# Routing of the last expert layer split by sequence, with filler matmuls and a seven-bank gather

**Trace summary.** One profiled execution on the slowest core, in us unless ns is written; L12 is line 12 of the kernel. 1 busy time (PEld: TensorE's weight loads), 2 busy tenths in 40 slices (PEclk: granted clock), 3 DMA queues, 4 the chain that ended last, 5 costly groups with the idle time before them and its releaser, 6 DMA issues.

```text
span 476.9 us, 10149 instructions
## 1 busy us (share of the span) xinstructions
PE 437.4 (92%) x3526; PEld 313.5 (66%) x3526; DVE 265.0 (56%) x885; ACT 264.1 (55%) x673; POOL 129.1 (27%) x170
## 2 busy tenths in 40 slices
PE   5999998799999999999989799999977889999994
PEld 3766665556656665566979576766643458889983
DVE  1357645665555628575475547475635935455542
ACT  2268875466575737464253677688752364444441
POOL 4000012887878757970130100110000000000000
PEclk9999999899999999999999899999997999999999
DMA  8920000100101030000000000000000003333320
GB/s 266 357 86 2 1 1 18 33 19 19 34 18 33 18 108 2 1 0 1 2 0 1 2 3 2 2 1 2 1 3 0 1 2 116 113 113 108 101 86 22
DMA packets 15228, 20.23 MB, mean 42 GB/s; under 512 B 2163, under 2 KB 14027, under 8 KB 14931
## 3 DMA queue, kind: packets, MB, share of 16 engines
q1 hardware_dynamic: 14147, 19.18, 12.9%
q10 hardware_dynamic: 1040, 0.52, 0.4%
HBM read 19.43 MB, written 0.26 MB: 41 GB/s over the span
## 4 chain that ended last, share of the span: by engine, by line
PE 77%; DVE 8%; ACT 6%; POOL 4%; issue 3%; DMA 1%; POOLq 0%; SPq 0%; DVEq 0%; ACTq 0%
PE ps L1138 7%; PE ps L615 6%; PE ps L603 6%; PE ps L752 5%; PE ps L638 5%; PE ps L778 5%; PE ps L766 5%; PE ps L1122 4%; POOL region L527 3%; PE ps L740 3%; PE ps L1116 3%; PE ps L1101 3%; PE ps L917 3%; PE ps L1132 2%; PE ps L906 2%
## 5 line engine op out<-in xcount | busy, mean ns | idle before, releaser
L527 POOL TENSOR_SCALAR region<-region,XI 128x512 f32<-128x512 f32 x60 | 93.4, 1568 | 20.7 <-DVE XI L1572 20.7
L493 POOL TENSOR_TENSOR rstd<-ve,mhalf 128x2 f32<-128x2 f32 (+1 forms) x17 | 13.0, 765 | 306.6 <-DVE ve L1426 306.6
L1562 DVE CUSTOM_DVE_ANT_0 region<-ps,negpad,SN 128x512 f32<-128x512 f32 x64 | 46.4, 748 | 27.4 <-PE ps L752 27.4
L1162 ACT ACTIVATE region<-region,NM 128x128 f32<-128x128 f32 (+1 forms) x128 | 47.7, 449 | 7.1 <-DVE NM L1461 4.1
L1172 ACT COPY region<-ps 128x384 f32<-128x384 f32 (+1 forms) x96 | 38.2, 450 | 19.8 <-PE ps L615 19.6
L1237 ACT ACTIVATE region<-region,XM 128x513 f32<-128x513 f32 x64 | 45.7, 719 | 2.4 <-DVE XM L1562 2.4
L766 PEld LDWEIGHTS ps<-cs,region 128*128 128x128 f32 x256 | 29.3, 144 | 20.2 <-POOL region L527 11.6
L766 PE MATMUL ps<-cs,region 128*128 128x128 f32 x256 | 34.8, 280 | 6.9 <-POOL region L527 3.0
L615 PE MATMUL ps<-cs,region 128*128 128x128 f32 x256 | 40.2, 292 | 0.3 <-ACT region L1172 0.2
L1396 ACT COPY e0w<-ps 128x512 f32<-128x512 f32 x32 | 18.8, 586 | 37.8 <-PE ps L1116 37.8
L615 PEld LDWEIGHTS ps<-cs,region 128*128 128x128 f32 x256 | 28.5, 146 | 14.0 <-issue 8.8
(11 more groups left out here) (231 smaller groups left out, 799.0 us busy)
## 6 DMA issues: line engine op xcount, KB each, us to landing
w13r<-in_w_e SPq DMA_DIRECT2D x32, 176.0 KB
x0ring<-in_w_x SPq DMA_DIRECT2D x16, 192.0 KB
w2r<-in_w_e SPq DMA_DIRECT2D x32, 88.0 KB
e0w<-in_w_e SPq DMA_DIRECT2D x1, 2048.0 KB
hs<-in_halfs SPq DMA_DIRECT2D x1, 1024.0 KB
C<-in_ctx ACTq DMA_DIRECT2D x1, 512.0 KB, 4.2
region<-in_wq_t_x SPq DMA_DIRECT2D x1, 512.0 KB, 5.3
wo_all<-in_wo_x SPq DMA_DIRECT2D x1, 512.0 KB, 6.1
```

The lines of the kernel that those rows point to most:

```text
L527: last = nc.gpsimd.tensor_scalar(SR[:, v % HR, q, 0:S2], SR[:, v % HR, q, 0:S2], XI[:, v % HR, q:q + 1], None, ALU.mult)
L1162: last = nc.scalar.activation(probs, ps[:, 2 * (g % 2) + k, cols] if stage == A1 else probs, ACT.Exp, bias=NM[:, g % RING_A, 2 * k + q:2 * ...
L1562: last = nc.vector.tensor_tensor_reduce(out=SR[:, v % HR, q, 0:S2], in0=ps[:, 2 * k + q, :], in1=negpad[:, b, :], scale=1.0, scalar=SN[:, ...
```

**Timings so far.**

| what | value |
|---|---|
| time, median of three runs | 482.33 us |
| the profiled execution: its time | 478.7 us |
| the profiled execution: its span | 476.9 us |
| granted TensorE clock, mean of the span | 0.984 |
| TensorE matmul busy | 437.4 us (92%) |
| VectorE busy | 265.0 us (56%) |
| ScalarE busy | 264.1 us (55%) |
| TensorE's share of the chain that ended last | 77% |

**Computes.**

```python
scores = softmax(xf @ gate_w.T)                          # 512 x 64
_, idx = top_k(scores + gate_b, K)                       # K = 6
weights = take_along_axis(scores, idx, axis=1)
# every expert takes its tokens in order, the first CAP = 64 of them
xb = zeros((E, CAP, D)).at[se, pos].set(xf[tok], mode='drop')
h = silu(einsum('ecd,eid->eci', xb, w1)) * einsum('ecd,eid->eci', xb, w3)
yb = einsum('eci,edi->ecd', h, w2)
y = zeros_like(xf).at[tok].add(contrib * wf[:, None])    # contrib: yb of the token's slot
z = silu(xf @ ws1.T) * (xf @ ws3.T) @ ws2.T
x = layernorm(x + y + z)
```

**Patch.** Sequence 0's gate products, softmax, choice and half of the shared expert's hidden products are put between the steps of sequence 1's attention tail; sequence 1's follow after its norm. TensorE gets products of a zero matrix with 512 float16 columns (`keep_busy`), in four places: 12, 1, 3 and 4. The gather goes over seven PSUM banks in place of four, the product of the shared expert's two halves is made after the fourth group of one-hots, and its second matrix is applied after the gather.

```diff
@@ -346,7 +346,7 @@
             c = u % XC
             return OC[:, c, :] if u < XC else OC_late[c // 4][:, c % 4, :]
 
-        SEL_DONE = 10
+        CHOSEN, ROUTE_STEPS = 9, 10
         A0, A1, X1 = range(3)
 
         def seq_of(g):
@@ -376,6 +376,9 @@
 
         def known(t):
             return isinstance(t, int)
+
+        def gather_bank(g):
+            return (PT_BANK, PT_BANK + 1, Y_BANK, 0, 1, 2, 3)[g % 7]
 
         class x1m:
             flag = sem("x1m_flag")
@@ -1059,49 +1062,81 @@
                     pe.wait_ge(att.resid, 5)
                     turn(X, nm.X1_0, Y_BANK, (0, 1))
 
+            def gate_logits(b):
+                for t in range(2):
+                    tile = 2 * b + t
+                    last = nc.tensor.matmul(ps[:, PT_BANK + b, t * E1:(t + 1) * E1], XT[:, tile * P:(tile + 1) * P], g1w[:],
+                                            start=True, stop=True)
+                last.then_inc(e1.logits, 1)
+
+            def shared_hidden(b, parts):
+                for k in parts:
+                    last = nc.tensor.matmul(ps[0:F1, k, b * T:(b + 1) * T], ws13_sb[:, k, :], XT[:, b * T:(b + 1) * T],
+                                            start=True, stop=True)
+                if b and 3 in parts:
+                    last.then_inc(e1.zh_ps, 1)
+
+            def places(b):
+                pe.wait_ge(e1.sel, ROUTE_STEPS * b + CHOSEN)
+                for t in range(2):
+                    tile = 2 * b + t
+                    for j in range(tile + 1):
+                        g = G_CUM if j == tile else G_ONE
+                        last = nc.tensor.matmul(ps[:, PT_BANK + b, T + t * E1:T + (t + 1) * E1], hs[:, g:g + P], SELh[:, j, :],
+                                                start=(j == 0), stop=(j == tile))
+                last.then_inc(e1.count_ps, 1)
+
+            def keep_busy(n):
+                for _ in range(n):
+                    nc.tensor.matmul(ps[:, O_BANK, :], zh[:], hs[:, G_ONE:G_ONE + 512], start=True, stop=True,
+                                     skip_group_check=True)
+
             attention(L1_STEPS, between_l1)
             pe.wait_ge(turned_out, 13)
+            pe.wait_ge(ld.late, LATE)
+            gate_logits(0)
             sums(5)
+            pe.wait_ge(att.neg, 3 * 16)
+            shared_hidden(0, (0, 1))
             spread(5)
+            shared_hidden(0, (2, 3))
             out_proj(5)
 
-
             pe.wait_ge(att.resid, 6)
+            keep_busy(12)
             turn(X, nm.X1_1, Y_BANK, (2, 3))
+            keep_busy(1)
             pe.wait_ge(turned_out, 14)
-            pe.wait_ge(ld.late, LATE)
-            for t in range(NT):
-                last = nc.tensor.matmul(ps[:, 4, t * E1:(t + 1) * E1], XT[:, t * P:(t + 1) * P], g1w[:],
-                                        start=True, stop=True)
-            last.then_inc(e1.logits, 1)
-            pe.wait_ge(ld.late, LATE)
-            for k in range(4):
-                last = nc.tensor.matmul(ps[0:F1, k, :], ws13_sb[:, k, :], XT[:], start=True, stop=True)
-            last.then_inc(e1.zh_ps, 1)
-            pe.wait_ge(e1.sel, SEL_DONE)
-            for t in range(NT):
-                for j in range(t + 1):
-                    g = G_CUM if j == t else G_ONE
-                    last = nc.tensor.matmul(ps[:, 5, t * E1:(t + 1) * E1], hs[:, g:g + P], SELh[:, j, :],
-                                            start=(j == 0), stop=(j == t))
-            last.then_inc(e1.count_ps, 1)
-            pe.wait_ge(e1.z_mult, 1)
+            gate_logits(1)
+            places(0)
+            shared_hidden(1, (0, 1, 2, 3))
+            keep_busy(3)
+            places(1)
+            keep_busy(4)
+            pe.wait_ge(e1.parts, 4)
+            for g in range(8):
+                for t in range(NT):
+                    if g == 0 and t % 2 == 0:
+                        pe.wait_ge(e1.onehot, t // 2 + 1)
+                    if g and t == 0:
+                        pe.wait_ge(e1.onehot, g + 2)
+                    if g == 0 and t == 0:
+                        pe.wait_ge(e1.queue, 2)
+                    if g == 3 and t == 0:
+                        pe.wait_ge(e1.z_silu, 1)
+                    if g == 5 and t == 0:
+                        pe.wait_ge(e1.z_mult, 1)
+                    if g == 7 and t == 0:
+                        pe.wait_ge(e1.gather_act, 1)
+                    for part in (XH, XL):
+                        last = nc.tensor.matmul(ps[:, gather_bank(g), :], part[:, t, :],
+                                                PH[:, t, 8 * g:8 * g + 8, :].rearrange("p s e -> p (s e)"),
+                                                start=(t == 0 and part is XH), stop=(t == NT - 1 and part is XL))
+                last.then_inc(e1.gather_ps, 1)
             for t in range(NT):
                 for k in range(2):
                     nc.tensor.matmul(ps[:, O_BANK, t * P:(t + 1) * P], ZH[:, k, t * P:(t + 1) * P], ws2_sb[:, k, :],
                                      start=(t == 0 and k == 0), stop=False, skip_group_check=True)
-            pe.wait_ge(e1.parts, 2)
-            for g in range(8):
-                for t in range(NT):
-                    if t == 0:
-                        pe.wait_ge(e1.onehot, g + 1)
-                    if t == 0 and g >= 4:
-                        pe.wait_ge(e1.gather_act, g - 3)
-                    for part in (XH, XL):
-                        last = nc.tensor.matmul(ps[:, g % 4, :], part[:, t, :],
-                                                PH[:, t, 8 * g:8 * g + 8, :].rearrange("p s e -> p (s e)"),
-                                                start=(t == 0 and part is XH), stop=(t == NT - 1 and part is XL))
-                last.then_inc(e1.gather_ps, 1)
             pe.wait_ge(e1.gather_act, 8)
 
             def pair(t, r):
@@ -1373,19 +1408,24 @@
                     turn_out(13, XT[:, 0:T], ps[:, Y_BANK, 0:T])
 
             attention(L1_STEPS, between_l1)
+            def gate_exps(b):
+                act.wait_ge(e1.low, b + 1)
+                for t in range(2):
+                    tile = 2 * b + t
+                    last = nc.scalar.activation(EX[:, tile, :], ps[:, PT_BANK + b, t * E1:(t + 1) * E1], ACT.Exp,
+                                                bias=NMX[:, tile:tile + 1], accum_out=SX[:, tile:tile + 1])
+                last.then_inc(e1.ex, 1)
+
             heads_out(5)
+            gate_exps(0)
             turn_out(14, XT[:, T:2 * T], ps[:, Y_BANK, 0:T])
-            act.wait_ge(e1.low, 1)
-            for t in range(NT):
-                last = nc.scalar.activation(EX[:, t, :], ps[:, 4, t * E1:(t + 1) * E1], ACT.Exp, bias=NMX[:, t:t + 1],
-                                            accum_out=SX[:, t:t + 1])
-            last.then_inc(e1.ex, 1)
+            gate_exps(1)
             act.wait_ge(e1.zh_ps, 1)
             nc.scalar.activation(ZG[:], ps[0:F1, 0:2, :], ACT.Silu).then_inc(e1.z_silu, 1)
             for g in range(8):
                 act.wait_ge(e1.gather_ps, g + 1)
                 nc.scalar.copy(XBT[:, :, 8 * g:8 * g + 8].rearrange("p e s -> p s e"),
-                               ps[:, g % 4, :].rearrange("p (s e) -> p s e", s=8)).then_inc(e1.gather_act, 1)
+                               ps[:, gather_bank(g), :].rearrange("p (s e) -> p s e", s=8)).then_inc(e1.gather_act, 1)
 
             def pair(t, r):
                 p = r % 2
@@ -1767,16 +1807,6 @@
                     dve.wait_ge(x1m.flag, 3)
 
             attention(L1_STEPS, between_l1)
-            inverted(5)
-            divided(5)
-            resid(5)
-            norm_stats(nm.X1_1, half(R, 1), EPS_POST)
-            norm_apply(nm.X1_1, half(R, 1), half(X, 1))
-
-
-            def each(a):
-                return a.unsqueeze(2).broadcast_to([P, NT, E1])
-
             chosen = [0]
 
             def then1(ins):
@@ -1784,45 +1814,79 @@
                 ins.then_inc(e1.sel, 1)
                 dve.wait_ge(e1.sel, chosen[0])
 
-            dve.wait_ge(e1.logits, 1)
-            then1(nc.vector.tensor_reduce(MX[:], ps[:, 4, 0:NT * E1].rearrange("p (t e) -> p t e", t=NT), AX, ALU.max))
-            nc.vector.tensor_scalar(NMX[:], MX[:], -1.0, None, ALU.mult).then_inc(e1.low, 1)
-
-            dve.wait_ge(ln_done, normed(nm.X1_1))
-            nc.vector.tensor_copy(XH[:], X[:]).then_inc(e1.parts, 1)
-            dve.wait_ge(e1.parts, 1)
-            nc.vector.tensor_tensor(XL[:], X[:], XH[:], ALU.subtract).then_inc(e1.parts, 1)
-            dve.wait_ge(e1.ex, 1)
-            then1(nc.vector.reciprocal(MX[:], SX[:]))
-            then1(nc.vector.tensor_tensor(SC[:], EX[:], each(MX[:]), ALU.mult))
-            nc.vector.memset(SB[:, :, E1:], MARK)
-            then1(nc.vector.tensor_tensor(SB[:, :, 0:E1], SC[:], grow[:, E0:].unsqueeze(1).broadcast_to([P, NT, E1]), ALU.add))
-            for t in range(NT):
-                last = nc.vector.max(T8[:, t, :], SB[:, t, 0:E1])
-            then1(last)
-
-
```

(90 more changed lines are left out.)

**After the run.** Change in run time: -1.2%.

The changed kernel takes 473.08 us, the median of five runs (471.03 to 476.1), against 479.84 us of the kernel before, five runs with the three of above among them (478.96 to 483.4). The ratio of the two is 0.9884, 95% interval 0.9845 to 0.9923: faster by 1.2%, or 3.7 to 7.4 us. Executions that took over 1.5% more than the fastest of their kernel are left out of this and the later intervals, not out of the medians. The profiled execution took 471.03 us, its span 469.2 us.

The account below looks back on a forecast made before the run. The prediction took one chain to bound the kernel: last attention step, routing of four tiles, gather, expert pairs, with nothing to hide behind. 4.0 + 2.6 - 1.0 - 0.5 - 0.3 = 4.8 us, from 482.33 to 477.5 us, range 474.5 to 480.5.

Parts of the forecast that it names:

- 4.0 us for gate products to counts: Gate products to slot counts: 8.08 us falls to an estimated 4.1 with only two tiles left there, so 4.0 us gone.
- 2.6 us gained ahead of the gather: Counts to first gather product: 4.23 us falls to about 1.6 as the shared expert's product and second matrix move behind.
- 1.0 given back behind it: After the gather: the shared matrix's 2.05 us stands where the last copy's 1.02 us stood, costing 1.0 us.
- Seven banks: Gather: stays at 13.83 us for 64 products; seven banks don't help where PE is never kept waiting.
- The 0.3 us that the forecast set aside: Start of the gather: the first group may wait 0.3 us for its one-hots.
- full clock for the gate products: Gate products after the last norm: two tiles take half of 1.98 us at full clock, about 0.5 us.
- 0.5 us of delay: Attention tail: sequence 0's VectorE operations and the twelve fillers delay the residual and the last turn by about 0.5 us.
- The slower outcome that the forecast named: Gather: fillers don't hold the clock, half the gather runs at half speed, about 7 us more, 485 us; chance of slower 0.05.
- from 482.33 to 477.5 us: Whole kernel: the 4.8 us sum taken off the earlier kernel's 482.33 us gives 477.5 us.
- the sum of 4.8 us: Whole change: 4.0 + 2.6 - 1.0 - 0.5 - 0.3 = 4.8 us gained.
- the three costs: Given back: delay of residual and last turn 0.5 us, first group's wait 0.3 us, shared matrix behind the gather 1.0 us.

**Why the kernel got faster, and why the forecast range missed.**

The main cause is the split of the routing: with sequence 0 routed during sequence 1's attention tail, the stretch between attention's last product and the first product of the expert pairs is 3.5 us shorter. All of the change together brought this stretch from 35.98 us in one trace of the kernel before and 40.33 in another to 30.82 and 30.81 in two of the changed kernel. By what made it so, each from one trace:

- The split of the routing. With everything else of the change in place but all four tiles routed at once, the stretch took 34.30 us at full clock, against 30.82: 3.5 us for the split, 2.7 of them between gate products and counts (7.22 us for 4.54) and 0.8 from there to the gather (2.40 for 1.62). The whole kernel then took 479.0 us, 0.9965 of the kernel before (0.9906 to 1.0024), so without the split no clear gain is left. The forecast had 4.0 us for gate products to counts (8.08 to an estimated 4.1); 3.54 us were measured (8.08 to 4.54), and 0.86 us come with the clock alone: the gate products of all four tiles took 1.98 us at half clock and 1.12 at full. VectorE operations on half the columns don't take half the time: the match and replace of two tiles 0.50 us for 0.89, the selection compare 0.30 for 0.43.
- The shared expert behind the gather. With it put back ahead of the gather, over four banks and with the clock kept at 1.00, the stretch took 32.38 us: 1.6 us for the move. The forecast had 2.6 us gained ahead of the gather and 1.0 given back behind it; 2.61 and 0.72 were measured. Seven banks gave nothing, as forecast: the gather's first and 64th product began 13.60 us apart over four banks and 13.59 over seven. The 0.3 us that the forecast set aside for a wait of the first group for its one-hots did not come, as there is no gap between the 64.
- The zero products. The forecast took full clock for the gate products (about 0.5 us for two tiles) and charged 0.5 us of delay. The last turn (the transposition that the gate products need) did begin later, 8.22 us behind attention's end against 7.78 with the zeros taken out, 0.44 us; as it took 0.23 us at full clock in place of 0.51, only 0.15 us of it were left at the gate products. Their worth is the granted clock: with them taken out of the changed kernel it fell to 0.50, from 360.8 to 364.2 and from 367.6 to 371.0 us, and the stretch took 32.80 us, 2.0 more. In the times of whole executions this doesn't show: 474.72 us without them (four runs), 473.08 and 474.95 us with them (five and four). Nor do they always hold the clock. Added alone to the kernel before they did not: two falls, 41.14 us, the first fall ahead of them. Yet in the kernel without the split, which has the same TensorE instructions up to the counts, the clock stayed at 1.00. So whether it falls there differs from execution to execution, and that the shared expert's products in the tail make the changed kernel safe from it is not shown.

The slower outcome that the forecast named, a clock that falls on the gather, is real but did not meet either trace of the changed kernel, and its price was set too high: about 7 us in the forecast, where the gather took 1.6 and 1.7 us more (15.39 us for 13.83 over four banks, 15.66 for 13.97 over seven), as the clock rose again after its first products. It came without the zero products, and with the shared expert ahead of the gather, where the weight loads waited 1.2 us: 3.78 us for the second matrix and 15.39 for the gather, 3.3 us in the stretch, gone again with two more zero products. The Trainium skill, "TensorE: Matmul & The Clock Gate", section "HAM oscillation — how this bites in real kernels", tells of a wait between groups of matmuls after which the next group starts cold; its waits are for a DMA and some 3 to 5 us long. These two runs agree in what follows such a wait (0.50 behind it, 1.00 with it filled), at a shorter one. In the first trace of the kernel before, the weight loads waited 1.8 us in the same place and full clock followed (2.05 us for the second matrix), so the length of this one wait does not decide it.

What failed is the step "from 482.33 to 477.5 us": the base, and a term for the clock that the sum did not have. The measured 473.08 us lie 4.4 us from the forecast 477.5. First, 482.33 was the median of three runs that spread over 4.2 us; the median of five is 479.84, which is 2.5 us of the miss and chance. Second, by the medians the gain was 6.8 us and not 4.8, about 2 us. The forecast saw that the kernel before runs this stretch partly at half clock, but took one trace of it for its mean and put nothing for what it loses in other executions. In that trace most of the half clock lay over the shared expert's hidden products, beside the chain, while the second trace had 13.6 and 6.9 us of it in the same stretch and took 4.35 us more. The changed kernel had none there in either trace, so it also wins what the old one loses in such executions. How often they come is open: of 26 executions of the kernel before, 14 took 476.33 to 480.06 us and 12 took 482.01 to 485.26, and the trace with the longer stretch is one of the second group (482.85 us), while the one with the shorter took 478.7 us; but the changed kernel has two groups as well, six executions of 470.93 to 473.83 us and three of 476.07 to 477.04, and the traced one of its second group had the short stretch and a late end of attention. So the term fits the 2 us, but its size isn't shown, and the interval of the ratio (3.7 to 7.4 us) holds the 5.16 us of the two first traces as well.

That the sum of 4.8 us came close to 5.16 us is in part luck: the gain from gate products to counts was set 0.46 us too high, and the three costs (the delay, the first group's wait, the shared matrix at the end) together 0.8 us too high as well.

The 2.3 us by which attention ended sooner in the first trace of the changed kernel are none of its doing: in nine traces of kernels with the same instructions up to there, attention ended between 350.90 and 356.37 us, in two traces of the changed kernel at 351.31 and 356.37. The difference was there from the start on: the first product with the zero matrix, which both kernels have, began at 27.99 us before and at 25.58 us after, and in the nine traces between 23.82 and 29.04 us.

**What to carry to other kernels.**

Measure a stage from a fixed event to a fixed event, and not by the span: the changed kernel's repeated within 0.01 us while attention's end moved by 5, and the old one's showed the 4.35 us of the clock. Where a chain of small operations leaves TensorE waiting, put real work of the next part there first. What is left can be filled with products that do nothing, but test that in more than one execution, and look whether the wait that drops the clock lies ahead of the filler. A forecast in absolute time needs a range as wide as the spread of the runs it starts from, and a second trace of the kernel before, where the clock falls in the stage.

**What the runs showed of the hardware.**

The kernel before ran the same stage in 35.98 and in 40.33 us, by where the granted clock fell to half: 362 to 369 us in one execution, 356.4 to 370.0 and 373.4 to 380.3 us in the other. The Trainium skill, "TensorE: Matmul & The Clock Gate", Part 1, "What's actually happening", says that the cold stretch at a kernel's start differs from run to run of the same kernel. The traces agree: sixteen early records of one line took 3.58 us in the first trace of the kernel before and 1.95 in the changed kernel's, and the same product behind them began between 23.82 and 29.04 us. The recorded clock is no measure of it: from 18.5 to 22 us, over the 3.58 us, it reads 1.00, and in the other trace it reads 1.00 over the 1.95 us too. In the stage that is judged here clock and products agree: the gather's products began 0.22 us apart at 1.00 and 0.43 us apart at 0.50. The kernel before shows such a difference in the middle of a kernel too. With float16 products of a matrix of zeros in the waits the granted clock stayed at 1.00 in this stage in four traces; without them it fell in all three. In two more it fell with them: ahead of them and at a later wait in one, at a later wait in the other. Once the clock has fallen they cost more: twelve took 4.70 us in place of 2.76.
